# Vision tower on 8 cores: all eight images embedded at the beginning, each from a buffer of its own

**Trace summary.** One profiled execution on the slowest core, in us unless ns is written; L12 is line 12 of the kernel. 1 busy time (PEld: TensorE's weight loads), 2 busy tenths in 40 slices (PEclk: granted clock), 3 DMA queues, 4 the chain that ended last, 5 costly groups with the idle time before them and its releaser, 6 DMA issues.

```text
span 563.3 us, 9798 instructions; the slowest of 8 cores (545.7 to 563.3 us)
## 1 busy us (share of the span) xinstructions
PE 493.3 (88%) x3694; PEld 459.2 (82%) x3694; DVE 374.3 (66%) x868; ACT 246.1 (44%) x604; POOL 120.7 (21%) x113
## 2 busy tenths in 40 slices
PE   6377789999999999999979988899889979879997
PEld 6366688888988889888868887799888969878997
DVE  1157788989979899797996536956666556532131
ACT  0033448486584965749566333233333232324000
POOL 4026041423414233152331211310110110100000
PEclk8768989999999999999989989899999999989999
DMA  8601000140231302211025126999999999999111
GB/s 197 154 1 33 12 2 0 34 126 1 58 102 36 122 4 68 88 44 72 13 88 143 42 73 191 328 269 274 267 268 265 260 261 265 289 282 240 33 55 32
DMA packets 39514, 71.68 MB, mean 127 GB/s; under 512 B 4012, under 2 KB 29036, under 8 KB 39372
## 3 DMA queue, kind: packets, MB, share of 16 engines
q1 hardware_dynamic: 38348, 69.90, 46.0%
q10 hardware_dynamic: 1120, 1.17, 0.8%
HBM read 51.57 MB, written 6.89 MB: 104 GB/s over the span
## 4 chain that ended last, share of the span: by engine, by line
PE 29%; DMA 28%; DVE 24%; ACT 12%; issue 3%; POOL 2%; SPq 1%; ACTq 1%; DVEq 0%; POOLq 0%
DMA ein<-ys 20%; PE ps L1310 7%; ACT S L554 6%; DVE den L666 5%; PE ps L399 4%; DVE tok_part L859 4%; PE ps L784 4%; DMA xn<-in_b 4%; DMA cys<-ys 3%; ACT PT L563 3%; PE ps L460 2%; PE ps L439 2%; DVE ys L1278 1%; SPq L1175 1%; PE ps L456 1%
## 5 line engine op out<-in xcount | busy, mean ns | idle before, releaser
L1235 ACT ACTIVATE hid<-ps,b1T 128x128 f32<-128x128 f32 x192 | 53.1, 376 | 110.3 <-PE ps L1207 110.3
L554 ACT ACTIVATE S<-S,mn 99x99 f32<-99x99 f32 x192 | 61.9, 407 | 25.9 <-DVE mn L653 25.9
L1278 DVE COPY ys<-ps 128x384 f32<-128x384 f32 x32 | 17.8, 557 | 62.6 <-DMA ein<-ys 54.4
L700 POOL TENSOR_TENSOR k_rest<-qk_twice,k_high 32x594 fp32r<-32x594 f32 x24 | 33.2, 1382 | 71.1 <-ACT k_high L533 69.9
L738 PE MATMUL ps<-xn2T,phiT 96*128 96x198 f32 x256 | 48.3, 338 | 0.0
L784 PE MATMUL ps<-xn,E 99*128 99x193 f32 x256 | 46.5, 330 | 0.1
L738 PEld LDWEIGHTS ps<-xn2T,phiT 96*128 96x128 f32 x256 | 44.0, 194 | 0.2
L784 PEld LDWEIGHTS ps<-xn,E 99*128 99x128 f32 x256 | 41.7, 190 | 1.3 <-ACT E L818 0.3
L1201 PE MATMUL ps<-ehT,ew 128*128 128x128 f32 x312 | 39.3, 275 | 0.7 <-DVE ehT L1269 0.7
L1223 PE MATMUL ps<-ew,hid 128*128 128x192 f32 x216 | 39.4, 334 | 0.0
L1201 PEld LDWEIGHTS ps<-ehT,ew 128*128 128x128 f32 x312 | 38.4, 192 | 0.9 <-issue 0.9
(11 more groups left out here) (127 smaller groups left out, 966.2 us busy)
## 6 DMA issues: line engine op xcount, KB each, us to landing
ew<-in_w SPq DMA_DIRECT2D x44, 576.0 KB, 11.2
early<-in_w SPq DMA_DIRECT2D x20, 576.0 KB, 11.5
ein<-xs SPq DMA_DIRECT2D x64, 96.0 KB, 2.1
combine_scratch<-Td SPq DMA_DIRECT2D x7, 792.0 KB, 4.5
CT_all<-combine_scratch SPq DMA_DIRECT2D x7, 792.0 KB, 10.0
ein<-ys SPq DMA_DIRECT2D x56, 96.0 KB, 7.4
early<-in_xT SPq DMA_DIRECT2D x8, 588.0 KB, 7.1
out<-h_all SPq DMA_DIRECT2D x8, 148.5 KB
```

Of the source, the lines that this page charges most:

```text
L554: p = act.activation(s, s, ACT.Exp, bias=mn[:, t, n:n + 1], scale=-1.0)
L700: pool.tensor_tensor(head_keys(k_rest, g), qk_twice[32 * g:32 * (g + 1), 1, :, :], head_keys(k_high, g), ALU.subtract).then_inc(k_split_po ...
L1235: g = act.activation(hid[p % 2][:, u, m, :], ps[:, hidden_bank(p, u), m * 128:(m + 1) * 128], ACT.Gelu, bias=b1T[:, m, 2 * p + u:2 * p + u ...
```

**Timings so far.**

| | us |
|---|---|
| timed runs | 565.99, 568.0 |
| the profiled execution, its own time | 565.11 |
| its span on the slowest core (core 7) | 563.3 |
| spans of all cores | 545.7 to 563.3 |
| PE / DVE / ACT / POOL busy on core 7 | 493.3 / 374.3 / 246.1 / 120.7 |
| embedding matmuls (L399), 192 of them | 35.9 busy, 341 ns each |
| loads of images (`early<-in_xT`), 8 of 588 KB | median 7.1 from issue to landing |

**Reference program.**

```python
def reference(x, cls_tok, ...):
    h = patches(x) @ W.T + b                      # 196 patches of 768 values -> 192 features
    h = concat([cls_tok, cls_token + pos, h + pos])   # 198 tokens x 192
    h = h + attention(layernorm(h))               # 12 heads of 16, causal, softmax, projection
    h = h + soft_moe(layernorm(h))                # 64 experts x 16 slots, dispatch and combine softmax
    return h                                      # 64 images x 198 x 192
```

**Change tried.** Every image has its own input buffer now, in the first part of a tile `ein` that takes the dispatched rows later; the input is padded by two zero columns on the host, so that a partition's row is copied whole. The embedding writes one of three PSUM banks (3, 6, 7) and its sum with the positions goes straight to `h2_all`. Images 0 to 3 and half of 4 are embedded in turn -1, the rest in turn 0, between other steps; turns 1 to 6 have none. The order of loads is another, and the `keep_busy` calls of turns -1 and 0 are gone, apart from the 12 matmuls ahead of turn -1.

```diff
-        xT = [early[1 + u][:, 0:KC * TOK].rearrange("p (k t) -> p k t", k=KC) for u in range(2)]
+        xT = [ein[i][:, 0:KC * TOK].rearrange("p (k t) -> p k t", k=KC) for i in range(B)]
...
-            eng.dma_start(xT[i % 2][:, :, 2:TOK], xT_in[i]).then_inc(x_loaded[i % 2], 16)
+            eng.dma_start(xT[i], xT_in[i]).then_inc(x_loaded[i], 16)
...
         def setup_sp(sp):
             load_x(sp, 0)
...
             sp.dma_start(wv[FC:FC + 1, 0, :], bv_in).then_inc(wv_loaded, 16)
+            load_x(sp, 1)
+
+            sp.wait_ge(pos_loaded, 16 * len(pos_loads))
+            for i in range(2, 5):
+                load_x(sp, i)
             sp.dma_start(phiT[:, :, :, :], phiT_in).then_inc(phi_loaded, 16)
             sp.wait_ge(dve_set, 2)
...
-            load_x(sp, 1)
+            for i in range(5, B):
+                load_x(sp, i)
...
+        EMBED_BANKS = (3, 6, 7)
...
-                    wait_past(pe, h2_ready, i - 1)
+                    wait_past(pe, h_ready, i - len(EMBED_BANKS) + 1)
...
-                dve.tensor_tensor(h[:, :, :], ps[0:TT, 3, 0:2 * EMB].rearrange("p (t e) -> p t e", t=2),
+                dve.tensor_tensor(h2_all[:, i, :, :],
+                                  ps[0:TT, embed_bank(i), 0:2 * EMB].rearrange("p (t e) -> p t e", t=2),
                                   posb[:, :, :], ALU.add).then_inc(h_ready, 1)
...
-        PE_ORDER = ["a.s0", "n.spread", "n.x3", "e.embed0", "a.s1", "e.embed1", "m.turn2", "a.s2", "m.l0", "a.p0",
+        PE_FIRST = ["h.0", "h.1", "e.turn1", "h.2a", "e.q0", "e.q1", "e.q2", "h.2b", "e.v", "h.3", "h.4a"]
+        ACT_FIRST = ["e.turn1", "e.qk", "e.v"]
+        DVE_FIRST = ["h.0", "e.stats", "e.norm1", "h.1", "h.2", "e.spread0", "e.spread1", "p.norms", "h.3", "e.k"]
+        PE_SECOND = ["a.s0", "h.4b", "h.5", "a.s1", "h.6", "a.s2", "h.7", "a.p0", "a.p1", "e.turn1", "a.p2", "a.w0",
+                     "e.q0", "e.q1", "e.q2", "a.w1", "a.proj", "e.v"]
+        DVE_SECOND = ["h.4", "a.s0", "h.5", "e.stats", "a.s1", "e.norm1", "h.6", "a.s2", "h.7", "p.phi", "a.weigh0",
+                      "e.spread0", "e.spread1", "a.weigh1", "e.k", "a.proj"]
+        PE_ORDER = ["a.s0", "n.spread", "n.x3", "a.s1", "m.turn2", "a.s2", "m.l0", "a.p0",
...
-        DVE_ORDER = ["a.s0", "n.x3", "m.norm2", "a.s1", "a.s2", "e.embed", "e.norm1", "m.slot0", "m.slot1",
+        DVE_ORDER = ["a.s0", "n.x3", "m.norm2", "a.s1", "a.s2", "e.stats", "e.norm1", "m.slot0", "m.slot1",
...
-                if s == "e.turn1" and i == -1:
-                    keep_busy(pe, 7, 12)
-                if s == "a.s0" and i == 0:
-                    keep_busy(pe, 7, 14)
-                if s == "a.p1" and i == 0:
-                    keep_busy(pe, 7, 6)
-                if s == "a.p2" and i == 0:
-                    keep_busy(pe, 7, 8)
...
                 setup_sp(sp)
                 load_w1(sp, 0)
+                load_w1(sp, 1)
+                load_w2(sp, 1)
+                sp.wait_ge(Z_ready, B)
+                load_w2(sp, 0)
                 for i in range(B):
-                    if i + 2 < B:
-                        sp.wait_ge(Z_ready, i + 1)
-                        load_x(sp, i + 2)
...
+    xT = np.pad(xT, ((0, 0), (0, 0), (0, 0), (2, 0)))
```

More of the change, by code:

```diff
@@ L35, in vit_tower @@
 ):
-    B, _, KC, NPATCH = xT_in.shape
+    B, _, KC, TOK = xT_in.shape
     EMB = WT_in.shape[2]
-    TOK = NPATCH + 2
     TT = TOK // 2
@@ L100, in vit_tower @@
         ew1 = [sb("ew1_0", [128, 3, HID])]
-        early = [sb(f"early{u}", [128, max(KC * TOK, 3 * HID, 2 * HC * EMB)]) for u in range(3)]
+        early = [sb(f"early{u}", [128, max(KC * EMB, 3 * HID, 2 * HC * EMB)]) for u in range(3)]
         h2_all = sb("h2_all", [TT, B, 2, EMB])
@@ L131, in vit_tower @@
         parity = sbp(phase_a, "parity", [128, 1])
-        xT = [early[1 + u][:, 0:KC * TOK].rearrange("p (k t) -> p k t", k=KC) for u in range(2)]
+        xT = [ein[i][:, 0:KC * TOK].rearrange("p (k t) -> p k t", k=KC) for i in range(B)]
         ew2 = [early[u][:, 0:2 * HC * EMB].rearrange("p (u c e) -> p u c e", u=2, c=HC) for u in (0, 2)]
         ew1.append(early[1][:, 0:3 * HID].rearrange("p (c f) -> p c f", c=3))
-        h = sbp(phase_a, "h", [TT, 2, EMB])
         hb = sbp(phase_a, "hb", [TT, 2, EMB])
@@ L176, in vit_tower @@
         w2_loaded = [sem(f"w2_loaded{u}") for u in range(NW2)]
-        x_loaded = [sem(f"x_loaded{u}") for u in range(2)]
+        x_loaded = [sem(f"x_loaded{i}") for i in range(B)]
         WT_loaded = sem("WT_loaded")
@@ L269, in setup_dve @@
         def setup_dve(dve):
[L270 to L275, removed]
+            dve.memset(posb[0:1, 0, :], 0.0).then_inc(dve_set, 1)
             dve.memset(vaug[:, :, :, :], 1.0)
@@ L385, in keep_busy, with embed_bank @@
                 pe.matmul(ps[:, bank, 0:128], ident[:, :], ident[:, :], start=True, stop=True)
+        EMBED_BANKS = (3, 6, 7)
+        def embed_bank(i):
+            return EMBED_BANKS[i % len(EMBED_BANKS)]
         class pe_att:
@@ L393, in embed @@
                         pe.wait_ge(WT_loaded, 16)
-                        pe.wait_ge(dve_set, 1)
-                    pe.wait_ge(x_loaded[i % 2], (i // 2 + 1) * 16)
-                    wait_past(pe, h2_ready, i - 1)
+                    pe.wait_ge(x_loaded[i], 16)
+                    wait_past(pe, h_ready, i - len(EMBED_BANKS) + 1)
                 for k in range(KC):
-                    mm = pe.matmul(ps[0:TT, 3, t * EMB:(t + 1) * EMB], xT[i % 2][:, k, t * TT:(t + 1) * TT],
+                    mm = pe.matmul(ps[0:TT, embed_bank(i), t * EMB:(t + 1) * EMB], xT[i][:, k, t * TT:(t + 1) * TT],
                                    WT[:, k, :], start=(k == 0), stop=(k == KC - 1))
@@ L478, in weigh @@
             @staticmethod
-            def weigh(pe, i, part, embedded):
+            def weigh(pe, i, part):
                 pe.wait_ge(PT_copied, i * GROUPS + 2 + part)
@@ L485, in weigh @@
                 if part == 0:
-                    pe.wait_ge(h_ready, embedded)
+                    pe.wait_ge(h_ready, B)
                     wait_past(pe, h2_ready, i)
@@ L583, in embed, with stats1 @@
                 dve.wait_ge(Z_ready, i + 1)
-                wait_past(dve, hb_ready, i)
                 if i == 0:
                     dve.wait_ge(posb_ready, 1)
-                dve.tensor_tensor(h[:, :, :], ps[0:TT, 3, 0:2 * EMB].rearrange("p (t e) -> p t e", t=2),
+                dve.tensor_tensor(h2_all[:, i, :, :],
+                                  ps[0:TT, embed_bank(i), 0:2 * EMB].rearrange("p (t e) -> p t e", t=2),
                                   posb[:, :, :], ALU.add).then_inc(h_ready, 1)
-                layernorm_stats(dve, i, h, st1, mv1, h_ready, st1_ready, mv1_ready)
+            @staticmethod
+            def stats1(dve, i):
+                layernorm_stats(dve, i, h2_all[:, i, :, :], st1, mv1, h_ready, st1_ready, mv1_ready)
             @staticmethod
@@ L596, in norm1 @@
                 for t in range(2):
-                    s_ = dve.tensor_scalar(xn1[:, t, :], h[:, t, :], mv1[:, t, 0:1], rs1[:, t:t + 1],
+                    s_ = dve.tensor_scalar(xn1[:, t, :], h2_all[:, i, t, :], mv1[:, t, 0:1], rs1[:, t:t + 1],
                                            ALU.subtract, ALU.mult)
@@ L926, in run_pe @@
                     keep_busy(pe, 0, 4)
-                if s == "a.s0" and i == 0:
-                    keep_busy(pe, 7, 14)
-                if s == "a.p1" and i == 0:
-                    keep_busy(pe, 7, 6)
-                if s == "a.p2" and i == 0:
-                    keep_busy(pe, 7, 8)
-                if s in ("e.embed0", "e.embed1"):
-                    pe_att.embed(pe, i + 1, int(s[7]))
+                if s[0] == "h":
+                    for t in {"": (0, 1), "a": (0,), "b": (1,)}[s[3:]]:
+                        pe_att.embed(pe, int(s[2]), t)
                 elif s == "e.turn1":
@@ L948, in run_pe @@
                 elif s in ("a.w0", "a.w1"):
-                    pe_att.weigh(pe, i, int(s[3]), min(i + 2, B))
+                    pe_att.weigh(pe, i, int(s[3]))
                 elif s == "a.proj":
@@ L1015, in run_dve @@
                     continue
-                if i == -1 and s == "e.k":
+                if s == "p.norms":
                     setup_norms_dve(dve)
-                if i == 0 and s == "e.embed":
+                elif s == "p.phi":
                     setup_phi_dve(dve)
-                if s == "e.embed":
-                    dve_att.embed(dve, i + 1)
+                elif s[0] == "h":
+                    dve_att.embed(dve, int(s[2]))
+                elif s == "e.stats":
+                    dve_att.stats1(dve, i + 1)
                 elif s == "e.norm1":
@@ L1080, in run_pool @@
                 wait_past(pool, h2_ready, i + 1)
-                pool.tensor_tensor(hb[:, :, :], h[:, :, :],
+                pool.tensor_tensor(hb[:, :, :], h2_all[:, i + 1, :, :],
                                    bproj[:, :].unsqueeze(1).broadcast_to([TT, 2, EMB]),
```

(14 more changed lines are left out.)

**Effect.** Run time went up by 1.6%.

The change made the kernel slower: 577.8 us median of 11 runs beside 566.1 us median of 10 runs of the kernel before. In some executions, of both kernels, the cores of one die ran at a lower clock; without these the ratio is 1.0162, 95% interval 1.0121 to 1.0203, some 9 us. The profiled execution took 572.98 us, its span on the slowest core (core 5) is 571.2 us.

A forecast was written before the change was run, and what follows sets the result against it. The prediction took the start to be bound by the bias load, and turns 2 to 6 by embeddings on the chain. Start -9, turn 0 +6, turns 2 to 6 -11: 567 - 9 + 6 - 11 = 553 us, range 544 to 566.

The forecast's parts named there:

- the embeddings stand on the chain, 1.95 us twice a turn: Turns 2 to 6: each image's embedding, two halves of 1.95 us, was said to lie on the chain of waits.
- 2.2 of the 3.9 us per turn: Turns 2 to 6: gain counted from removing the embeddings, 11 us over five turns; next to nothing in turn 1.
- the DVE's masking as the next limit: Turns 2 to 6: without embeddings the DVE's masking would limit, so only 2.2 of 3.9 us per turn gained.
- Turn 0, said to lose 6 us: Turn 0 takes up three and a half embeddings of 3.9 us; first scores to first turned probabilities grows from 10.6 to about 17 us.
- The earlier start from the loads: Start: biases land near 16 us, image 0's first turn starts near 20 instead of 30.6 us, 10 us gained.
- What the embeddings ahead of the first scores give back: Turn -1: image 2 and h.2a, h.3 ahead of the first scores cost 1 to 5 us of the gained 10.
- Experts and end said to stay as they are: After the turns: the experts and the end of the kernel were said not to change.
- The way to a slower kernel that the prediction gave, about 572 us,: Bias load lands after 24 us, half clock through turn -1, DVE returns 1 us per turn; no separate chance given.

**Why the prediction was wrong.**

The main cause of the measured outcome: the six embeddings that the change takes out of turns 1 to 6 cost next to nothing there. They filled a wait of the PE for the DVE and kept its clock at 2.4 GHz. Without them the six turns take 7.1 us more; moved ahead, they cost 4.8 us before the first scores and most of 10.1 us in turn 0, more than the 10.4 us that the new loads bring. With 14 unused matmuls per turn put in their place, the new kernel went from 1.0162 to 0.9988 of the old one's time, 9.8 us.

- **The failed step: "the embeddings stand on the chain, 1.95 us twice a turn", so "2.2 of the 3.9 us per turn" are gained, 11 us.** Turns 1 to 6 took 7.1 us more (213.7 after, 206.6 before), a miss of 18 us. The chain of waits showed the embedding, but a chain names what ended last, not by how much: the DVE's second masking started 6.99 us after the turn's first scores with and without embedding, as it stood behind a normalization whose first operation takes 2.40 us beside the GpSimd's subtraction and 0.37 us without. The prediction did name the DVE's masking as the next limit, but not that it was the limit already. The busy times that it quoted for turns 2 to 6 (PE 31.45 of 33 us) are those of turn 1, which has no such subtraction; in turn 2 they are 32.53 of 34.5. Even at full clock, with unused matmuls in the embeddings' place, the six turns are only 2.1 us shorter than before (204.5). The idle PE then lost its clock, 0.90 to 0.95 granted on the mean of a turn where it had been 1.00, which the prediction looked for in turn -1 only. Leaving five sixths of these embeddings out of the old kernel, and changing nothing else, made it slower too, 1.0066 (1.002 to 1.0113).
- **Turn 0, said to lose 6 us: right in kind, too small.** It lost 10.1. The stretch from the first scores to the first turned probabilities was forecast at about 17 us; with unused matmuls back in the waits it took 17.0 at full clock, and the turn 38.2 us (granted clock 0.91 to 0.96), which is the 6 us forecast for the work. In the new kernel the stretch took 18.6 us at 0.90 and the turn 42.1 at 0.74 to 0.82. These other 4 us are the clock, held up before by the 28 unused matmuls that the change removed from that turn. What their removal costs was not in the sum.
- **The earlier start from the loads (their order and whole rows): right.** The biases were forecast by 16 us, the first turning of image 0's tokens on the PE by 20: measured 16.5 and 20.7. With the loads changed alone the first scores came 10.4 us earlier and the kernel took 553.5 us, ratio 0.9814.
- **What the embeddings ahead of the first scores give back: mis-sized.** One us was taken in the sum, of a stated 1 to 5; it is 4.8 (first scores at 38.8 us, 34.0 with the loads alone). The half embedding ahead of q took 4.16 us with the clock at half, where it takes 1.95 at full clock; some of that came back, as q itself then ran at a higher clock (2.46 instead of 4.32 us). The rest is an order of steps that the sum didn't have: the DVE's copies of q and k stand behind the sum of image 2 in its list and start at 30.67 us, 24.49 with the loads alone.
- **Experts and end said to stay as they are: right**, 210.2 us before and 209.3 after.
- **The way to a slower kernel that the prediction gave, about 572 us,** had other reasons: it let the bias load stay slow, which it did not, and had the DVE give back less. Its half clock in turn -1 was seen in part (those 4.16 us). It did not see that removed PE work can lengthen a turn by the clock.

The sum with the measured terms: -10.4 + 4.8 + 6.2 + 3.9 + 7.1 - 1.9 (turn 7 and the rest) = +9.7 us. Its terms are the loads, the work ahead of the first scores, the work and the clock of turn 0, turns 1 to 6, and the rest. The clock is 3.9 of it in turn 0 and 9.2 in turns 1 to 6 (213.7 - 204.5), where the 2.1 us gained at full clock stand against it; the unused matmuls that gave back the 3.9 us took 1.2 us ahead of turn 0 themselves.

The wait of the DVE bears out what the Trainium skill says in "SBUF — State Buffer", section "Who interferes with whom": a `tensor_scalar` can take a port pair that it shares with the GpSimd, and whichever started first holds it for its whole instruction. The trace agrees: the subtraction started at 120.34 us and ended at 123.62, the normalization started at 121.34 and its first operation took 2.40 us.

That a slowed clock follows an idle stretch is also what the Trainium skill describes in "TensorE: Matmul & The Clock Gate", section "HAM oscillation — how this bites in real kernels", for waits on a DMA. Here the wait is for the DVE, and the rows show the same: after 2.92 and 0.76 us of idle time the score matmuls took 0.86 us for two instead of 0.52.

**What to carry to other kernels.**

Before work is taken off an engine, ask of each piece what the next reader waits for besides: look at the other engine's own timeline between the two steps, not at the chain alone, and measure the same distance in a turn with and without the piece. Here work that sat in a wait was free, and on TensorE it also held the clock; if such work must go, put unused matmuls in its place or take the wait away, and time it. A change that bundles several parts should be timed part by part: here the new order and form of the loads alone were worth 1.9% (1.2 to 2.5%), and the rest of the change turned it into a loss of 1.6%.

**What the runs showed of the hardware.**

- Less work made the kernel slower: in the kernel before, with 10 of the 12 matmuls of an embedding left out per turn, turns 2 to 6 went from 34.9 us to 35.4 and 36.5 us by turns, the mean granted clock from 1.00 to 0.95 and 0.91.
- The GpSimd's subtraction of 1584 columns (3.3 us) made a DVE `tensor_scalar` of 192 columns that ran beside it last 2.40 instead of 0.37 us; with 198 columns subtracted (0.6 us) it took 0.36 us.
- With some 2.8 instead of 4.8 MB of loads asked for before the biases had landed (the sum of their sizes), and the images copied in whole rows, the last piece of the biases landed 12.9 instead of 22.4 us after it was asked for.
